# Angles and exponents of a first table as TensorE products with a diagonal, and group means from TensorE sums

## The diff under test

A diagonal of the steps (16 x 40 x 16) is built once. For part 0, the products of a row of modes with the steps, before made by a transpose of the row into PSUM and a multiplication on VectorE, are made by one TensorE product of the row with the diagonal, and read from PSUM by the operations that follow. For the second group, two whole passes of ScalarE for the means are replaced by eight TensorE products of x with the matrix of ones for each image, summed in PSUM, and a ScalarE pass over the 256 columns of it. The order of the instructions ahead of the loop changes on TensorE, ScalarE, VectorE and GpSimd.

```diff
+            pool.tensor_tensor(step_diag[:, :, :], steps[0:PART, 0:ENT].unsqueeze(2).to_broadcast([PART, ENT, PART]),
+                               ident[0:PART, 0:PART].unsqueeze(1).to_broadcast([PART, ENT, PART]), ALU.mult
+                               ).then_inc(s_diag, 1)
...
-            newton(0)
             pool.wait_ge(g_sum, 2)
             pool.wait_ge(s_turned, 2)
-            for i in range(3):
-                angles(1, i)
+            angles(1, 0)
+            angles(1, 1)
+            newton(0)
+            angles(1, 2)
...
+            def unit_mean_of_sums(U):
+                act.wait_ge(x_summed, U - 1)
+                whole_pass(junk[:, 0:L], st_ps[:, L:2 * L], ACT.Copy, negm[:, 1, U - 2:U - 1], s_as,
+                           scale=-1.0 / (GC * 2 * L))
...
-                act.activation(flat(ang, c, i), flat(ang, c, i), ACT.Exp).then_inc(g_mod, 1)
+                act.activation(flat(ang, c, i), flat(ang, c, i) if c else first_exponents(i), ACT.Exp).then_inc(g_mod, 1)
...
             for i in range(3):
                 moduli(0, i)
-            unit_squares(1)
-            group_squares(0)
             for kind in range(2):
                 doubled(kind)
-            variance(0)
-            act.wait_ge(s_turn, 1)
-            turned_rows(0, 4, p_turn[:, 0], s_turned)
-            turned_rows(4, 6, p_turn[:, 1], s_turned)
-            act.wait_ge(s_first, 3)
...
-            unit_mean(2)
-            unit_mean(3)
-            split(0)
+            act.wait_ge(s_first, 2)
...
+            unit_mean_of_sums(2)
+            unit_squares(1)
+            group_squares(0)
+            act.wait_ge(s_turn, 1)
+            turned_rows(0, 4, p_turn[:, 0], s_turned)
+            turned_rows(4, 6, p_turn[:, 1], s_turned)
+            variance(0)
             act.wait_ge(s_kturn, 1)
             for kind in range(2):
                 turned_rows(6 + 4 * kind, 10 + 4 * kind, p_kturn[:, kind], s_kturned)
+            split(0)
             split(1)
-            group_mean(1)
             unit_squares(2)
+            unit_mean_of_sums(3)
             split(2)
...
+            def x_sum(U):
+                pe.wait_ge(x_loaded[U], 16)
+                for k in range(GC * 2):
+                    ins = pe.matmul(st_ps[:, L:2 * L], ones[:, :], x_sb[:, U, k // 2, L * (k % 2):L * (k % 2) + L],
+                                    start=k == 0, stop=k == GC * 2 - 1)
+                ins.then_inc(x_summed, 1)
+
+            def times_steps(out, r, i, first_entry):
+                lo, hi = PIECES[i]
+                for a in range(2):
+                    ins = pe.matmul(out.rearrange("p (e a h) -> p e a h", a=2, h=PART)[:, :, a],
+                                    srcs[0:PART, r + a].rearrange("p d n -> p (d n)"),
+                                    step_diag[:, first_entry:first_entry + hi - lo, :].rearrange("k e h -> k (e h)"),
+                                    start=True, stop=True)
+                return ins
...
+            pe.wait_ge(s_diag, 1)
+            pe.wait_ge(s_dt, 1)
+            keep_clock_up_first(6)
             pe.wait_ge(s_tau, 1)
-            for r in range(4):
-                turn_first(r)
+            for i in range(3):
+                lo, hi = PIECES[i]
+                times_steps(first_angles(i), 0 if i else 2, i, lo - HIGH if i else 0).then_inc(g_ang, 1)
             pe.wait_ge(s_xz, 6)
-            for r in range(4, 6):
-                ins = turn_first(r)
-            ins.then_inc(s_first, 1)
+            pe.wait_ge(s_dconst, 5)
+            for i in range(3):
+                lo, hi = PIECES[i]
+                times_steps(first_exponents(i), 4, i, lo - HIGH if i else LOW).then_inc(g_expo, 1)
+            mean_sum(0)
+            pe.wait_ge(g_frac, 2)
             for r in range(6):
                 ins = turn(p_turn[:, r // 4, 128 * (r % 4):128 * (r % 4) + 128], r)
             ins.then_inc(s_turn, 1)
-            mean_sum(0)
-
-            pe.wait_ge(g_mod, 2)
-            keep_clock_up_first(5)
-            dev_sum(0)
+            pe.wait_ge(g_sine, 2)
+            pe.wait_ge(negm_done, 1)
+            x_sum(2)
             pe.wait_ge(s_kdup, 1)
             for r in range(6, 10):
                 ins = turn_first(r)
             ins.then_inc(s_first, 1)
+
+            pe.wait_ge(g_mod, 3)
             exchange(0)
             pe.wait_ge(s_kdup, 2)
             for r in range(10, 14):
                 ins = turn_first(r)
             ins.then_inc(s_first, 1)
             mode_sums(0)
+            dev_sum(0)
+            pe.wait_ge(g_frac, 3)
             for r in range(8):
                 ins = turn(p_kturn[:, r // 4, 128 * (r % 4):128 * (r % 4) + 128], 6 + r)
             ins.then_inc(s_kturn, 1)
-            mean_sum(1)
+            pe.wait_ge(ve_done, 1)
+            x_sum(3)
             y_factor(0)
             pe.wait_ge(s_turned, 2)
-            keep_clock_up(5)
+            keep_clock_up(3)
             first_product(0)
...
-            angles(0)
-            angles(1)
-            angles(2)
...
-            exponents(0)
...
-            exponents(1)
...
-            exponents(2)
```

More of the change, by code:

```diff
@@ L139, in conv_block @@
         xz = sb("xz", [P, 2 * N], where=gen)
+        step_diag = sb("step_diag", [PART, ENT, PART], where=gen)
         gen.close()
@@ L175, in conv_block @@
         s_turned = sem("turned_in_sbuf")
-        s_first = sem("first_turned_in_psum")
+        s_diag = sem("steps_diagonal_ready")
+        s_first = sem("first_k_turned_in_psum")
         s_firsted = sem("first_k_imaginary_in_sbuf")
@@ L180, in conv_block @@
         s_as = sem("scalar_statistics_chain")
+        x_summed = sem("second_group_summed_over_partitions")
         g_ang = sem("angles_ready")
@@ L244, in mean_count @@
         def mean_count(gg):
-            return 2 * gg + 1 if gg < 3 else gg + 3
+            return (1, None, 4)[gg] if gg < 3 else gg + 2
         def dev_count(gg):
-            return 2 * gg + 2 if gg < 2 else gg + 4
+            return gg + 2 if gg < 2 else gg + 3
         def table(buf, c, i):
@@ L259, in high, with piece, first_angles, first_exponents @@
             return table(osc, c, 0)
+        def piece(bank, i):
+            lo, hi = PIECES[i]
+            return bank[:, 0:(hi - lo) * 2 * PART]
+        def first_angles(i):
+            return piece((p_turn[:, 0], p_turn[:, 1], p_kturn[:, 0])[i], i)
+        def first_exponents(i):
+            return piece((gen_ps, p_kturn[:, 1], p_first[:, 1])[i], i)
         def first_place(r):
-            bank, k = (1, r - 6) if 6 <= r < 10 else (0, r if r < 6 else r - 4)
-            return bank, PART * k
+            return (r - 6) // 4, PART * ((r - 6) % 4)
         def first_rows(rows):
@@ L526, in _, with whole_pass @@
             junk = u_sb[:, 3].rearrange("p c t q -> p (c t q)").bitcast(BF16)
+            passes = [0]
+            def whole_pass(out, src, func, of, done, **how):
+                if passes[0]:
+                    act.wait_ge(s_as, passes[0])
+                passes[0] += 1
+                act.activation(out, src, func, accum_out=of, **how).then_inc(done, 1)
             def unit_mean(U):
                 act.wait_ge(x_loaded[U], 16)
[L530 to L533, removed]
+                whole_pass(junk, x_sb[:, U].rearrange("p c w -> p (c w)"), ACT.Copy,
+                           st[:, U // 2, 2 * (U % 2):2 * (U % 2) + 1], s_as, scale=1.0 / (GC * 2 * L))
+            def unit_mean_of_sums(U):
+                act.wait_ge(x_summed, U - 1)
+                whole_pass(junk[:, 0:L], st_ps[:, L:2 * L], ACT.Copy, negm[:, 1, U - 2:U - 1], s_as,
+                           scale=-1.0 / (GC * 2 * L))
             def unit_squares(U):
[L536 to L539, removed]
+                whole_pass(junk, x_sb[:, U].rearrange("p c w -> p (c w)"), ACT.Square,
+                           sq[:, U // 2, U % 2:U % 2 + 1], s_as, bias=negm[:, U // 2, U % 2:U % 2 + 1])
             def group_mean(gg):
@@ L547, in group_squares @@
             def group_squares(gg):
-                act.wait_ge(s_as, 4 * gg + 4)
+                act.wait_ge(s_as, passes[0])
                 act.activation(st[:, 1 - gg, 4:6], sq[:, gg, :], ACT.Copy, scale=1.0 / (GC * 2 * L)).then_inc(dev_done, 4)
@@ L590, in deviation @@
                 act.activation(negm[:, q, :], means, ACT.Copy, scale=-1.0).then_inc(negm_done, 1)
-                act.wait_ge(negm_done, gg + 1)
+                act.wait_ge(negm_done, gg)
                 for u in range(2):
@@ L649, in _ @@
                 moduli(0, i)
+            for kind in range(2):
+                doubled(kind)
+            act.wait_ge(s_first, 2)
+            act.activation(turned[:, 10:14, 0:PART], p_first[:, 1, 0:4 * PART].rearrange("p (r h) -> p r h", h=PART),
+                           ACT.Copy).then_inc(s_firsted, 1)
+            unit_mean_of_sums(2)
             unit_squares(1)
             group_squares(0)
-            for kind in range(2):
-                doubled(kind)
```

(53 more changed lines are left out.)

## The program it belongs to

```python
def _ssm_kernel(A_re, A_im, C_re, C_im, log_dt, L):
    A = A_re + 1j * A_im
    C = C_re + 1j * C_im
    dt = jnp.exp(log_dt)
    dtA = dt[:, None] * A
    K = C * (jnp.exp(dtA) - 1.0) / A
    vand = jnp.exp(dtA[:, :, None] * jnp.arange(L, dtype=dtA.real.dtype))
    return 2.0 * jnp.einsum('chn,hnl->chl', K, vand).real
...
# u = _gn(x): groups of 4 channels, mean and variance over the group
# k1, k2 = forward and flipped backward kernels of each axis
u_f = jnp.fft.rfftn(u, s=(P1, P2), axes=(-2, -1))
y_f = jnp.einsum('bhmn,chmn->bchmn', u_f, k_f)
y = jnp.fft.irfftn(y_f, s=(P1, P2), axes=(-2, -1))[..., :L1, :L2]
y = y + jnp.einsum('bhxy,ch->bchxy', u, D)
...
return x + y
```

## Baseline

| | before |
|---|---|
| median of 3 runs | 742.65 us (742.52 to 742.73) |
| the profiled execution, its own time | 742.5 us |
| its span in the profile | 740.5 us |
| PE busy | 710.2 us (96%) |
| POOL busy | 630.8 us (85%) |
| DVE busy | 592.0 us (80%) |
| ACT busy | 531.2 us (72%) |
| granted TensorE clock, mean | 1.000 |

### Its profile

How to read it: one execution, slowest core, us unless ns; L and a number is a source line. 1 busy time by engine, 2 the same in 40 slices (tenths; PEclk the granted TensorE clock), 3 DMA queues, 4 the chain that set the end, 5 groups by cost and what they waited for, 6 DMA issues and landing times.

```text
span 740.5 us, 17572 instructions
## 1 busy us (share of the span) xinstructions
PE 710.2 (96%) x6806; PEld 625.6 (84%) x6806; DVE 592.0 (80%) x1043; ACT 531.2 (72%) x669; POOL 630.8 (85%) x778
## 2 busy tenths in 40 slices
PE   1689999999999999999999999999999999999998
PEld 1578888888888888888888888888888888888887
DVE  8895999779977798878987799777997777875545
ACT  6888779676777778766886667777777667676651
POOL 1389999999989898999989899898989987877770
PEclk9999999999999999999999999999999999999999
DMA  8474686976777775877777767878658687655333
GB/s 310 175 217 140 225 271 222 312 249 205 260 247 256 257 227 214 271 240 251 245 246 255 237 216 245 269 241 278 208 206 279 236 276 244 224 165 165 126 133 148
DMA packets 134802, 170.14 MB, mean 230 GB/s; under 512 B 3008, under 2 KB 68800, under 8 KB 134720
## 3 DMA queue, kind: packets, MB, share of 16 engines
q1 hardware_dynamic: 134720, 169.03, 69.1%
HBM read 101.39 MB, written 67.63 MB: 228 GB/s over the span
## 4 chain that ended last, share of the span: by engine, by line
PE 87%; POOL 5%; DVE 3%; ACT 2%; issue 2%; DMA 0%; POOLq 0%; ACTq 0%
PE y_ps L758 43%; PE z_ps L739 42%; POOL t_sb L455 2%; POOL xl L445 2%; PE gen_ps L789 1%; POOL ang L402 1%; ACT u_sb L532 1%; PE gen_ps L777 1%; ACT u_sb L607 0%; PE st_ps L719 0%; POOL g_a L402 0%; PE z_ps L758 0%; ACT xh L614 0%; ACT u_sb L537 0%; DMA a_in<-in_params 0%
## 5 line engine op out<-in xcount | busy, mean ns | idle before, releaser
L739 PE MATMUL z_ps<-W,xh 128*128 128x256 f16 x2048 | 344.3, 273 | 1.4 <-POOL xl L445 1.3
L758 PE MATMUL y_ps<-W,zh 128*128 128x256 f16 x2032 | 342.9, 273 | 1.7 <-DVE zl L891 0.9
L445 POOL TENSOR_TENSOR xl<-u_sb,xh 128x1024 f16<-128x1024 f32 x128 | 274.2, 2142 | 38.4 <-ACT xh L614 38.4
L739 PE MATMUL z_ps<-W,xl 128*128 128x256 f16 x1024 | 278.5, 272 | 0.0
L758 PE MATMUL y_ps<-W,zl 128*128 128x256 f16 x1016 | 275.3, 271 | 0.0
L891 DVE SCALAR_TENSOR_TENSOR zl<-z_ps,zh 128x512 f16<-128x512 f32 x256 | 164.5, 684 | 135.9 <-ACT zh L622 135.8
L622 ACT ACTIVATE zh<-z_ps 128x1024 f16<-128x1024 f32 x128 | 130.8, 1022 | 132.8 <-PE z_ps L739 130.7
L739 PEld LDWEIGHTS z_ps<-W,xh 128*128 128x128 f16 x2048 | 198.8, 98 | 27.2 <-POOL xl L445 1.6
L758 PEld LDWEIGHTS y_ps<-W,zh 128*128 128x128 f16 x2032 | 194.8, 96 | 30.2 <-issue 1.5
L455 POOL TENSOR_SCALAR t_sb<-x_sb,t_coef 128x512 f32<-128x512 f32 x256 | 203.4, 806 | 0.0
L913 DVE SCALAR_TENSOR_TENSOR t_sb<-y_ps,y_bc,t_sb 128x512 f32<-128x512 f32 x254 | 178.4, 741 | 1.2 <-PE y_ps L758 0.7
(11 more groups left out here) (141 smaller groups left out, 348.8 us busy)
## 6 DMA issues: line engine op xcount, KB each, us to landing
x_sb<-in_x SPq DMA_DIRECT2D x64, 1024.0 KB, 6.1
out<-t_sb SPq DMA_DIRECT2D x63, 1024.0 KB, 5.4
W<-v_rows SPq DMA_DIRECT2D x31, 1032.0 KB, 8.3
W<-v_rows SPq DMA_DIRECT2D x8, 129.0 KB, 3.9
v_rows<-v SPq DMA_DIRECT2D x32, 16.0 KB
out<-t_sb SPq DMA_DIRECT2D x1, 512.0 KB, 2.7
out<-t_sb SPq DMA_DIRECT2D x2, 256.0 KB, 2.3
c_in<-in_coefs SPq DMA_DIRECT2D x1, 256.0 KB, 2.5
```

What stands on the lines that cost most here:

```text
L445: pool.tensor_tensor(xl[:, n % 4], u_sb[:, n % 4], xh[:, n % 4], ALU.subtract).then_inc(xl_done, 1)
L739: ins = pe.matmul(z_ps[:, n % 2, i, L * t:L * t + L], u[:, n % 4, 2 * i + s, t, :], W[:, g % 2, row + half, s:s + L], start=n_mm == 0, sto ...
L758: ins = pe.matmul(second_out(n, i, s), z[:, n % 2, 2 * i + t, s, :], W[:, w, row + half, t:t + L], start=n_mm == 0, stop=n_mm == 5)
```

## Timing with the edit

Run time went up by 0.79%.

The change made the kernel slower: 748.89 us (median of 4 runs, 748.11 to 749.08) against 742.69 us, a ratio of 1.0079 (95% interval 1.0064 to 1.0094). The profiled execution took 748.11 us, its span is 746.2 us (740.5 before), so 5.7 us longer.

A forecast was written before the change was run, and what follows sets the result against it. Bound by the front end, ScalarE's splits then GpSimd: most of 3.3 us won on VectorE is lost waiting for splits, GpSimd's xl moves from 41.92 to 41.1-42.4 us, net -0.8 to +0.5, likeliest -0.5 us: 742.1 us, range 740.7 to 743.4.

The forecast's parts named there:

- The path: Front end before TensorE's steady run: ScalarE's splits, then GpSimd's xl, set its start; last wait reaching TensorE 0.8 us at 66 us.
- The root, at 26.23 us before, moves to about 29.5 to 31 us: GpSimd's reciprocal square root of the first group's variance, ahead of the splits; coefficients 2.1 us later, first split 31.7 to 33 us.
- A second term: Before the root: ScalarE's squares and first group's variance move behind the turns; GpSimd makes two angle tables first, 1.6 us.
- The eight sums of x: TensorE, ahead of the turns that the v rows and ScalarE need: sixteen overlapping records, estimated at 3.5 to 7 us.
- the chain to the v rows can run up to 3 us earlier: VectorE before the loop: loses about 1.5 us of angle products and 1.8 us of exponent products.
- The way from the first to the third split: ScalarE's splits before the loop: 0.6 us shorter, with the turned rows already out and one mean a small pass.
- The way to the slower side that was named: TensorE's sums of x slow throughout hold turns about 2.5 us longer, delaying first root and all splits: 744.3 us.
- Lower clock in the loop: Follow-up experiments' rival: TensorE stretches at granted clock 0.5, 34 to 37 and 51 to 54 us, are the loss; no chance given.

## Looking back

### Why the prediction was wrong

The main cause: the sum over partitions that gives the first group's mean stood in TensorE's order behind 8.9 us of table products at half speed, and ScalarE, on which the first group's variance, the root on GpSimd and all splits hang, idled 4.85 us for it. Three kernels whose tables ran at the same slow speed where they were profiled (1.91 us for four records of 256 columns) size the parts. The change took 748.89 us. With the first sum of x on TensorE cut from eight products to one it took 746.59 us, so that sum cost 2.3 us. With the mean's product also moved ahead of the exponents it took 743.89 us, so the late mean cost 2.7 us. The last 1.3 us to the 742.62 us of the kernel before are not shown. Three more runs bear this out: with the mean's product alone moved it took 744.86 us, though there the tables ran faster as well in the execution that was profiled; with the table products left where they were but sped up by idle-filling products (whose results nobody reads) from 3.7 us on, the kernel took 745.32 us; with the sums of x undone and the mean left late it still took 746.95 us.

Point by point:

- The path was read rightly. The prediction said that the loop would shift by what the splits, then GpSimd's xl, shift. From the start of one xl of the loop (63.89 us before, 69.57 us after) to the end it is 676.6 us in both. With the mean moved, with the first sum of x cut to one product of eight, with both, and with the second half undone it is 676.5 us each time, in the earlier-filled kernel 677.2 us. The stretch behind that xl passed every shift on; ahead of it, a long stretch of TensorE at the lower level cost 0.8 us in one run. GpSimd was said to work almost without a pause from 41.92 us on; it did wait 1.77 us for ScalarE before its xl at 56.69 us, a wait that the change left at 1.76 us.
- The step that failed: "The root, at 26.23 us before, moves to about 29.5 to 31 us". It began at 35.69 us. The sum priced the table products only as work taken off VectorE; it had no term for what stood behind them on TensorE. The mean's inputs were ready at 12.55 us and its product started at 18.94 us. ScalarE's negation of it was 4.4 us late (15.17 to 19.56 us), and so were the squares, sines and exponentials behind it (the exponentials began at 24.79 us, 20.39 before); then the sums of x held the turns, for which ScalarE waited 3.41 us more. A check of the new order on TensorE for the one small product that another engine waits for would have found it: six products of 128 to 256 columns for angles, and as many for exponents, stand ahead of it, and the exchange's products had shown the slow price (634 to 796 ns a record before 27 us, 380 ns late).
- A second term was too small: what the new places of ScalarE's squares (behind the turns) and of GpSimd's two angle tables (1.6 us, ahead of the root) cost. With the mean early and the sum of x cut, the root still began at 31.67 us and the first split at 34.10 us, above the 29.5 to 31 us and the 31.7 to 33 us that were forecast for the whole change.
- The eight sums of x, put at 3.5 to 7 us, took 5.89 us, and held the turns to 28.75 us, as said. Cut to one product of eight they gave back 2.3 us; where the mean was moved as well, 1.0 us more (744.86 to 743.89), where the faster tables had already taken part of it.
- "The change takes ... off VectorE, so the chain to the v rows can run up to 3 us earlier": its last source of the k rows was begun 1.5 us earlier (25.06 to 23.59 us), and what it won was lost in waits. Its reads of the angles from PSUM took 0.6 us longer in all than those from SBUF, and its chain for the step sizes ended 0.64 us late: 0.24 us because the parameters had landed later (it began at 3.02 us, 2.78 before), and 0.4 us while GpSimd, which now builds the diagonal first, was running its own operations beside it.
- The way from the first to the third split, put 0.6 us shorter, was 0.5 us shorter (31.78 to 39.41 us before, 38.13 to 45.29 us after). Right.
- The way to the slower side that was named, slow sums of x that hold the turns about 2.5 us longer, to 744.3 us (742.1 and 2.5 make 744.6), was of the right kind but covered a small part of it: the slow speed struck the tables, not only the sums.
- Lower clock in the loop: the first of the second products (`y_ps`) ran at a granted clock of 0.54 for 3 us. With idle-filling products in the pause ahead of it the time stayed (748.47 us), as TensorE then waited 1.19 us for GpSimd.

What stays open is the last 1.3 us. With the mean moved and the sum cut, the kernel took 743.89 us against 742.62 us; the mean and the turns were as early as before or earlier (15.24 and 23.67 us against 15.17 and 25.19), but the first split was at 34.10 us, 2.3 us late. In that kernel the first group's squares still stand behind the turns and GpSimd makes 1.6 us of angles before the root, which began at 31.67 us instead of 26.23. That these two are the cause is argued from the trace; putting them back was not tried.

### What to carry to other kernels

Moving work to an engine that seems idle can put it ahead of a small operation that this engine owes to others: list, for the engine that receives the work, each product whose result another engine waits for, and where it now stands in the order. Price TensorE's products in a start-up phase from records of the same phase, where a float32 record of 256 columns took 629 ns against 380 ns in the loop. Passes taken from an engine gain nothing if its next input comes later by as much: here 4.1 us of ScalarE's passes were replaced by 8.3 us of waits.

### What the runs showed of the hardware

TensorE stayed at the lower of its levels through 9 us of table products over 16 partitions in the kernel after, and the same products ran at the higher one in another kernel. The kernel after, line 813 (records: ns min/median/max, first and last start):

```profile
L813 PE MATMUL p_kturn<-step_diag,srcs x8: 629/629/629, 12.8 to 16.7; 16*128 16x256 f32 x8
L813 PE MATMUL p_first<-step_diag,srcs x4: 629/629/629, 17.1 to 18.4; 16*128 16x256 f32 x4
```

TensorE had been busy since 6.60 us but for one pause of 0.6 us, and the records at 17 to 18 us are as long as those at 12.8 us. With the mean moved, TensorE did the same up to there (idle-filling from 6.75 us, a pause of 0.6 us, tables from 10.25 us), and its table records took 374 to 377 ns from 11 us on; so the record doesn't show that the 16 partitions are the reason. In that kernel the granted clock fell to 0.5 at 13.6 us, while the table products ran without a pause, and rose at 20.5 us, amid the sums over 128 partitions. In the kernel filled from 3.7 us, 5.5 us of products of 128 partitions stood ahead of the tables. Their weight loads shortened from 333 to 192 ns at about 7 us, and the tables began at 2.4 GHz (1.02 us for four records of this form); the granted clock fell to 0.5 at about 14.1 us, again during the table products, and rose at about 24.3 us, amid the sums over 128 partitions that had begun at 19.02 us. The Trainium skill, in "TensorE: Matmul & The Clock Gate", Part 1, says that the default state is throttled and activity releases the throttle; the trace of that kernel agrees, where the level rose within its idle-filling products; the kernel after had run 2.9 us of such products and 8.9 us of table products, and was still at the lower level at 18 us.

The granted clock of a stretch read 1.00 in the kernel after from 9 to 33 us, although a record of 256 columns took 629 ns there, against 379 ns for the shortest of the sums of x of the same width. Later stretches can mislead too: in the kernel without the sums of x the granted clock read 1.00 from 42 to 45 us, while pairs of records took 0.61 to 0.63 us that took 0.38 us from 46.9 us on. The length of a record is the surer sign of the level. The same page, in a note under "Seeing it yourself", warns that the trace's clock events can be unreliable; this case agrees.

VectorE's smallest operations took longer at the start where GpSimd was running: one of 128x2 elements, begun at 3.02 us beside GpSimd's 16x640 product (2.32 to 3.58 us), ended at 3.62 us, and the next, begun at 3.65 us beside GpSimd's 128x128 product (3.60 to 4.05 us), ended at 4.08 us; they took 0.60 and 0.43 us, and 0.17 us each in the kernel before. The Trainium skill, "SBUF — State Buffer", section "SBUF: two separate sides", describes the port pair that the two engines share as an exclusive lock on which the loser fully blocks; the two durations fit a wait for the other's end, but no run here separated it.
